# The call's other preparation of the second attention: one projection matmul for both rope parts, weights split beside the first feed-forward network, key copies on SyncE's queue

### What does this kernel compute?

```python
x = x + _layernorm(_L0_attn_ref(_layernorm(x), Wq, bq, Wk, bk, Wv, bv, Wo, bo))
x = x + _layernorm(_L0_ffn_ref(_layernorm(x), w1, w2, w3))     # sigmoid(x1) * x2, ternary weights
x = x + _layernorm(_L1_attn_ref(_layernorm(x), wq, wk, wv, wo))
x = x + _layernorm(_L1_ffn_ref(_layernorm(x), w_gate, w_up, w_down))

def _L1_attn_ref(x, wq, wk, wv, wo):
    q, k, v = x @ wq, x @ wk, x @ wv          # 32, 8 and 8 heads of 8
    q, k = _apply_rope(q, cos, sin), _apply_rope(k, cos, sin)
    # x_even * cos - x_odd * sin, x_even * sin + x_odd * cos
    scores = q @ k.T / HEAD_DIM ** 0.5        # causal
    return (softmax(scores) @ v) @ wo
```

### Which lines change?

The weights and the pair-swapped weights of the second attention lie side by side in one buffer, so one matmul makes both into 128 rows; VectorE multiplies once with a table of 128 rows, and a float32 matmul with a folding matrix adds the two halves in PSUM. The copies of the keys' high parts are transfers of SyncE's queue, and the early query stacks are GpSimd's. GpSimd's normaliser without a root has 14 awaited steps for 18 and now also serves the first chunk of `e_norm`. Each subtraction of the weight split waits for a finished hidden block. On VectorE the second chunk's addition comes ahead of the first chunk's low parts.

```diff
         done(pool.tensor_scalar(of(self.sd), of(self.sd), -0.5, self.SEED, ALU.mult, ALU.add))
         done(pool.tensor_copy(of(self.guess).bitcast(I32), of(self.sd)))
-        done(pool.tensor_scalar(of(self.ratio), of(self.ratio), -0.5, None, ALU.mult))
-        for n in range(3):
+        for last in range(2):
             done(pool.tensor_tensor(of(self.factor), of(self.guess), of(self.guess), ALU.mult))
             done(pool.tensor_tensor(of(self.factor), of(self.factor), of(self.ratio), ALU.mult))
-            done(pool.tensor_scalar(of(self.factor), of(self.factor), 1.5, None, ALU.add))
-            done(pool.tensor_tensor(of(self.rstd if n == 2 else self.guess), of(self.factor), of(self.guess), ALU.mult))
-        done(pool.tensor_tensor(of(self.sd), mean, of(self.rstd), ALU.mult))
+            done(pool.tensor_scalar(of(self.sd), of(self.factor), *((0.375, -1.25) if last else (-0.703952253, 1.68191409)), ALU.mult, ALU.add))
+            if last:
+                done(pool.tensor_tensor(of(self.sd), of(self.factor), of(self.sd), ALU.mult))
+                done(pool.tensor_scalar(of(self.sd), of(self.sd), 1.875, None, ALU.add))
+            done(pool.tensor_tensor(of(self.rstd if last else self.guess), of(self.sd), of(self.guess), ALU.mult))
+        pool.tensor_tensor(of(self.sd), mean, of(self.rstd), ALU.mult).then_inc(self.product_ready, 1)
+        pool.wait_ge(self.product_ready, g + 1)
         pool.tensor_scalar(of(self.shift), of(self.sd), -1.0, None, ALU.mult).then_inc(self.norm_ready, 1)
 
...
-    e_norm = Moments(c, f"{name}_e", by_chunk, ctx, 0 if following else 1)
+    e_norms = [Moments(c, f"{name}_e{ch}", [group], ctx, 0 if following else 1, ch == CHUNKS - 1) for ch, group in enumerate(by_chunk)]
...
         if following:
-            c.keep_clock(pe, 1, 14)
-            turn_pairs(pe, 0, f_scaled, f_lo, f_turned)
-            c.keep_clock(pe, 1, 6)
+            turn_pairs(pe, 0, f_scaled[0], f_lo, f_turned)
+            c.keep_clock(pe, 1, 20)
             pe.wait_ge(f_lo, GRP)
             following.project(pe, 0)
+            turn_pairs(pe, 1, f_scaled[1], f_lo, f_turned)
             following.project(pe, 1)
-            turn_pairs(pe, 1, f_scaled, f_lo, f_turned)
+            following.rope_sum(pe, 0)
             pe.wait_ge(f_lo, GRP * CHUNKS)
             following.project(pe, 2)
+            following.rope_sum(pe, 1)
             following.project(pe, 3)
-            pe.wait_ge(e_added, NT)
+            following.rope_sum(pe, 2)
+            following.rope_sum(pe, 3)
+            pe.wait_ge(e_added[1], TPC)
             following.values(pe, 0)
             following.values(pe, 1)
...
         else:
-            f_norm.root(act, 0)
-            e_norm.root(act, CHUNKS - 1)
-            f_scaled.scalar(act, 0)
+            f_norms[0].root(act, 0)
+            f_scaled[0].scalar(act, 0)
             high_pairs(act, 0, in_chunk, f_turned, f_hi)
-            f_norm.root(act, 1)
-            f_scaled.scalar(act, 1)
+            e_norms[1].root(act, 0)
+            f_norms[1].root(act, 0)
+            f_scaled[1].scalar(act, 0)
             high_pairs(act, 1, in_chunk, f_turned, f_hi)
             following.high(act, 0)
-            following.copy_keys(act, 0)
             following.high(act, 1)
-            following.stack_early(act)
             following.high(act, 2)
             following.high(act, 3)
-            following.copy_keys(act, 1)
             following.values_out(act, 0)
             following.values_out(act, 1)
...
-        if following:
-            e_norm.normaliser(dve, 0)
-            dve.wait_ge(entry_shifted, TPC)
-            add_scaled(dve, e_norm, f_norm, 0, made_tile, x_tile, e_added)
...
         else:
+            dve.wait_ge(entry_shifted, TPC)
+            add_scaled(dve, e_norms[0], f_norms[0], 0, made_tile, x_tile, e_added[0])
+            f_norms[0].normaliser(dve, 0)
+            f_scaled[0].vector(dve, 0)
             e_variance(CHUNKS - 1)
-            f_norm.normaliser(dve, 0)
-            f_scaled.vector(dve, 0)
-            e_norm.normaliser(dve, CHUNKS - 1)
+            e_norms[1].normaliser(dve, 0)
+            dve.wait_ge(r_shifted, TPC)
+            add_scaled(dve, e_norms[1], f_norms[1], 0, made_tile, x_tile, e_added[1])
             low_pairs(dve, 0, in_chunk, f_hi, f_lo)
-            dve.wait_ge(r_shifted, TPC)
-            add_scaled(dve, e_norm, f_norm, CHUNKS - 1, made_tile, x_tile, e_added)
-            f_norm.normaliser(dve, 1)
-            f_scaled.vector(dve, 1)
+            f_norms[1].normaliser(dve, 0)
+            f_scaled[1].vector(dve, 0)
             following.rotate(dve, 0)
             low_pairs(dve, 1, in_chunk, f_hi, f_lo)
             following.rotate(dve, 1)
             following.low_keys(dve, 0)
             following.rotate(dve, 2)
             following.low_queries(dve, 0)
+            following.rotate(dve, 3)
             following.stack_queries(dve, 0, 0)
-            following.rotate(dve, 3)
-            following.rope_sum(dve, 3)
             following.low_keys(dve, 1)
             following.low_queries(dve, 1)
...
@@ -1686,28 +1693,30 @@
             r.y_norm.normaliser_without_root(pool, 0)
             following.prepare_values(pool)
             r.x_norm.normaliser_without_root(pool, 0)
+            following.prepare(pool, hid_lo, ST + 1, 0, 1)
+            e_norms[0].normaliser_without_root(pool, 0)
+            following.prepare(pool, hid_lo, ST + 3, 1, 4)
             pool.wait_ge(r.y_norm.norm_ready, 1)
             add_shift(pool, r.y_norm, range(TPC, 2 * TPC), x_tile, r.x_scaled, r_shifted)
-            following.prepare(pool)
-            pool.wait_ge(entry_shifted, TPC)
-            pool.wait_ge(r_shifted, TPC)
+            pool.wait_ge(e_norms[0].norm_ready, 1)
+            add_shift(pool, e_norms[0], range(TPC), x_tile, f_scaled[0], shifted)
+            pool.wait_ge(e_norms[1].norm_ready, 1)
+            add_shift(pool, e_norms[1], [TPC, TPC + 1], x_tile, f_scaled[1], shifted)
+            pool.wait_ge(shifted, TPC + 2)
+            following.stack_early(pool)
+            add_shift(pool, e_norms[1], [TPC + 2, TPC + 3], x_tile, f_scaled[1], shifted)
         else:
             pool.wait_ge(r.y_norm.norm_ready, 1)
             add_shift(pool, r.y_norm, range(TPC), x_tile, r.x_scaled, shifted)
-        if following:
-            pool.wait_ge(e_norm.norm_ready, 1)
-            add_shift(pool, e_norm, range(TPC), x_tile, f_scaled, shifted)
-
-            pool.wait_ge(e_norm.norm_ready, 2)
-            for m, tiles in enumerate(((0, 1), (2,), (3,))):
-                following.rope_sum(pool, m)
-                add_shift(pool, e_norm, [TPC + i for i in tiles], x_tile, f_scaled, shifted)
 
     def sync(sp):
         if following:
             sp.wait_ge(*entered.contexts_made)
             following.sync(sp)
             for ch in range(CHUNKS):
+                if ch == CHUNKS - 1:
+                    following.copy_keys(sp, 0)
+                    following.copy_keys(sp, 1)
                 sp.wait_ge(shifted, TPC * ch + TPC)
                 for i in range(TPC * ch, TPC * ch + TPC):
                     following.take_own(sp, order[i])
...
-        widths = {"k": self.ROWS, "ks": self.ROWS, "q": D, "qs": D, "v": self.ROWS, "o": D}
+        widths = {"k": 2 * self.ROWS, "q": 2 * D, "v": self.ROWS, "o": D}
...
-        self.rope_tab = sb("rope_tab", [self.ROWS, 4, S])
+        self.rope_tab = sb("rope_tab", [2 * self.ROWS, 2, S])
+        self.fold = sb("fold", [P, self.ROWS])
...
-        for n, buf in self.raw.items():
-            sp.dma_start(buf[:, :, :], self.ins[f"L1_attn_w{n}"].rearrange("(k p) o -> p k o", p=P)).then_inc(self.loaded, 16)
-        sp.dma_start(self.rope_tab[:, :, :], self.ins["rope1"].rearrange("n p s -> p n s")).then_inc(self.loaded, 16)
+        for swapped, tail in enumerate(("", "s")):
+            rows = slice(swapped * self.ROWS, (swapped + 1) * self.ROWS)
+            sp.dma_start(self.raw["k"][:, :, rows], self.ins[f"L1_attn_wk{tail}"].rearrange("(k p) o -> p k o", p=P)).then_inc(self.loaded, 16)
+            to = self.raw["q"][:, :, :].rearrange("p k (j n) -> p k j n", j=self.J)
+            of = self.ins[f"L1_attn_wq{tail}"].rearrange("(k p) (j n) -> p k j n", p=P, j=self.J)
+            for k in range(KT):
+                sp.dma_start(to[:, k, :, rows], of[:, k, :, :]).then_inc(self.loaded, 16)
+        for n in "vo":
+            sp.dma_start(self.raw[n][:, :, :], self.ins[f"L1_attn_w{n}"].rearrange("(k p) o -> p k o", p=P)).then_inc(self.loaded, 16)
+        for swapped in range(2):
+            sp.dma_start(self.rope_tab[swapped * self.ROWS:(swapped + 1) * self.ROWS, :, :],
+                         self.ins["rope1"][swapped::2].rearrange("n p s -> p n s")).then_inc(self.loaded, 16)
...
+        pool.tensor_tensor(self.fold[:, :], self.c.ident[:, 0:self.ROWS], self.c.ident[:, self.ROWS:P], ALU.add).then_inc(self.ones_set, 1)
...
-    def prepare(self, pool):
-
```

(156 more changed lines are left out.)

25 lines of the change are left out of this document (13 added, 12 removed).

### What does the profiler show before the change?

The page is one execution under the profiler, slowest core; times in us unless marked ns, Lnnn a source line. Parts: engine busy times, 40 slices in busy tenths (PEclk is TensorE's granted clock), DMA queues, the critical chain, the costliest instruction groups (busy, mean ns, idle before and its releaser), DMA issues. The chain is left out here.

```text
span 630.4 us, 14263 instructions; the slowest of 8 cores (626.6 to 630.4 us)
## 1 busy us (share of the span) xinstructions
PE 563.8 (89%) x5396; PEld 393.0 (62%) x5396; DVE 525.1 (83%) x1007; ACT 423.5 (67%) x788; POOL 435.4 (69%) x407
## 2 busy tenths in 40 slices
PE   6987999999999999999999898778878679999896
PEld 5655777777777777676676676564446534444385
DVE  5988899998999999999999999787477977777255
ACT  4898788888879778788787776624423525656543
POOL 0499999999999998898998972056923380893010
PEclk8999999999999999999999999989878959999999
DMA  8855676665665656664664456770000013000000
GB/s 236 219 137 101 127 121 109 137 114 115 126 119 119 123 109 127 112 115 100 129 113 85 86 109 113 121 149 11 2 1 8 10 68 107 29 2 1 1 1 18
DMA packets 165397, 57.21 MB, mean 91 GB/s; under 512 B 155537, under 2 KB 161746, under 8 KB 165330
## 3 DMA queue, kind: packets, MB, share of 16 engines
q1 hardware_dynamic: 165330, 56.31, 44.1%
HBM read 18.00 MB, written 0.26 MB: 29 GB/s over the span
## 5 line engine op out<-in xcount | busy, mean ns | idle before, releaser
L805 PE MATMUL psum<-a_pt,a_v_hi 128*128 128x128 f16 x1152 | 112.2, 219 | 4.7 <-DMA a_pt<-a_halves_big 4.3
L1104 DVE TENSOR_REDUCE a_nmax<-psum 128x1 f32<-128x1024 f32 (+7 forms) x128 | 95.8, 750 | 13.1 <-PE psum L789 12.4
L805 PE MATMUL psum<-a_pt,a_v_lo 128*128 128x128 f16 x576 | 101.4, 219 | 0.0
L805 PEld LDWEIGHTS psum<-a_pt,a_v_hi 128*128 128x128 f16 x1152 | 92.4, 98 | 13.1 <-issue 5.2
L608 POOL TENSOR_TENSOR a_swp<-a_swp,a_sin 128x512 f32<-128x512 f32 x60 | 80.4, 1340 | 12.8 <-ACT a_swp L913 12.8
L616 POOL TENSOR_TENSOR a_rope<-a_swp,a_cosd 128x512 f32<-128x512 f32 x60 | 86.1, 1435 | 3.8 <-issue 0.4
L957 ACT ACTIVATE psum<-psum,a_nmax 128x1024 f32<-128x1024 f32 (+1 forms) x64 | 58.6, 915 | 15.2 <-DVE a_nmax L1104 15.1
L788 PE MATMUL psum<-a_k_hi,a_q_hi 128*128 128x384 f16 (+1 forms) x192 | 62.6, 326 | 3.5 <-POOL a_q_lo L623 1.5
L1099 DVE TENSOR_TENSOR a_halves_big<-psum,a_halves_big 128x1024 f16<-128x1024 f32 (+1 forms) x64 | 64.6, 1009 | 0.1
L788 PE MATMUL psum<-a_k_lo,a_q_hi 128*128 128x384 f16 (+1 forms) x192 | 62.5, 326 | 0.0
L2131 ACT ACTIVATE a_prob<-psum 128x1024 f32<-128x1024 f32 (+3 forms) x64 | 39.3, 652 | 34.5 <-PE psum L2091 22.0
(11 more groups left out here) (324 smaller groups left out, 1650.1 us busy)
## 6 DMA issues: line engine op xcount, KB each, us to landing
a_w_raw<-in_L_attn_Wqkv_dram SPq DMA_DIRECT2D x16, 384.0 KB, 3.5
a_wo_raw<-in_L_attn_Wo_dram SPq DMA_DIRECT2D x1, 2048.0 KB
f_raw<-in_L_ffn_w_dram SPq DMA_DIRECT2D x2, 704.0 KB, 8.5
x<-in_x_dram SPq DMA_DIRECT2D x2, 512.0 KB, 5.7
a_pt<-a_halves_big SPq DMA_TRANSPOSE x64, 4.1
a_pt<-a_halves_small SPq DMA_TRANSPOSE x64, 3.0
a_rope_tab<-in_rope_dram SPq DMA_DIRECT2D x1, 1024.0 KB, 10.2
f_raw<-in_L_ffn_w_gate_dram SPq DMA_DIRECT2D x1, 1024.0 KB, 4.8
```

What stands on the lines that cost most here:

```text
L805: last = pe.matmul(dst, vv[:, b, j, :], turned_block(p, part, j), start=(j == 0 and m == 0), stop=(j == BLOCKS[p] - 1 and m == 2))
L1104: dve.tensor_reduce(nmax[:, b, p:p + 1], scores_row(p), AX.X, ALU.max, negate=True).then_inc(max_done, 1)
```

### How long did it take before?

| | before |
|---|---|
| time, median of 3 | 632.93 us (632.92 to 634.78) |
| profiled execution | 632.16 us, span of the slowest core 630.4 us |
| spans of the cores | 626.6 to 630.4 us |
| mean granted TensorE clock | 0.963 to 0.978 of full speed |
| busy share | PE 89%, DVE 83%, POOL 69%, ACT 67% |

### What happened to the run time?

Faster: a run takes 1.0% less time than it did.

The kernel after takes 628.15 us (median of 4 runs, 627.41 to 628.61), the kernel before 633.86 in the same runs. The ratio is 0.9898, 95% interval 0.9855 to 0.9941: faster by 1.0%. Forecast were 624.5 us and a range of 620 to 628.5; the time lies at the upper edge.

The account below looks back on a forecast made before the run. The prediction took a relay between VectorE, GpSimd, ScalarE and TensorE as the bound; 3.5 + 1.5 + 4 - 1.5 + 1 = 8.5 us gained gave 624.5 us, range 620 to 628.5 in 8 of 10 cases.

Parts of the forecast that it names:

- A stall of 4.5 us and its low clock: Last hidden blocks of the first feed-forward network: spacing GpSimd's weight subtractions saves 2.5 us TensorE idle and 1 us clock, 3.5.
- the normaliser without a root: GpSimd's normaliser in the feed-forward network: its shorter chain without a root gives 1 us.
- the wide one: GpSimd's weight subtraction for the queries: it will still block VectorE once, so the stall counts only 3.5 us.
- The first addition without the wait for ScalarE's root: VectorE's addition at 470.03 follows the last hidden block directly, no longer waiting for ScalarE's root: 1.5 us gained.
- The relay of the projections: Second attention's projections: swapped ones share matmuls, GpSimd's sums become one matmul each, key copies leave ScalarE: 4 us gained.
- The new order: First half's low parts behind second half's addition on VectorE, three copies and two shifts at GpSimd's end: minus 1.5 us.
- the way to the other side: Before the projections: GpSimd copies and late transfers end after VectorE, TensorE drops to half clock, stall moves; about 636 us.

### Why was the prediction right in direction and 3.7 us too low?

The kernel became 1.0% faster (628.15 us for 633.86, ratio 0.9898), and the main cause is the merged projections with the fold on TensorE: from the second half's scaling (VectorE's last step of its normalisation; a half is a chunk of 512 tokens) to the first query selection a core takes 14.74 us for 18.73, and with this part alone and TensorE kept busy all eight cores take 15.2, at a ratio of 0.9891 (0.9811 to 0.9971) to the kernel before. On a typical core the account is, by the events' medians over the eight cores, each counted from the aggregate of the feed-forward network's entry norm on its own core: last hidden low part 3.5 us earlier, first addition another 1.8, then 2.8 lost in that addition and 1.1 on the way to the second half's scaling, 4.0 won in the projections, 1.15 lost at the barrier: 4.3 us. By the spans of the cores, the rest of the gain in time lies on the slowest core, which was 5.7 us behind the median core in 18 executions before and 3.1 in four after; that share is not firm, as it was 4.3 in four executions of the changed kernel with the key copies back on ScalarE. That the time still fell into the forecast range, at its edge, is partly luck: the gain of the stall came by other means, and the losses in the addition and at the barrier had no term.

- **A stall of 4.5 us and its low clock, counted as 3.5 us: this step failed.** The forecast took VectorE's long subtraction beside GpSimd's, TensorE's gap of 4.52 us and the clock of 0.62 behind it for the state of the kernel, but read them from the one core that the page showed. VectorE's subtraction of 5.67 us stood on core 6 alone; the other seven had 2.77 us for two subtractions instead of 1.47 and no such gap, and core 1 ended 0.3 us from core 6 all the same, since core 6 had entered the network 5.9 us earlier. On a typical core the last hidden low part did come 3.5 us earlier, by other means: 1.9 from the normaliser without a root (the scaling of the second chunk begins 15.23 us after the first aggregate for 17.15), counted as 1, and 1.6 from the undisturbed last block, which is what it gained without the six weight subtractions. (The normaliser has 16 instructions for 19, of which 15 are awaited and not 14, as the last product is awaited by a semaphore of its own.) Whether such stalls make the slowest core is not shown: before, 20 of 232 cores were over 5 us behind the median core, and none of them was traced; with the six weight subtractions left out it was 1 of 64, and that kernel took 0.6% less.
- **The first addition without the wait for ScalarE's root, 1.5 us: right at its start and given back at once.** The wait of 1.74 us behind the last block is gone. But GpSimd's subtractions, spaced behind the hidden blocks and behind a normaliser of its own, land on the addition: 5.74 us with its statistics for 2.91. The forecast had let the wide one block VectorE once, yet in the hidden blocks; there was no term for the addition. With these low parts left out the addition took 3.0 us, the first selection came 3.5 us earlier and the ratio to the kernel before was 0.9809 (0.9739 to 0.9879), which overlaps the change's own interval. The Trainium skill's page "SBUF — State Buffer", section "Who interferes with whom", says that a VectorE instruction with two SBUF inputs contends with a GpSimd instruction that reads SBUF, and that the one that comes first holds the shared port for its whole instruction. The addition's case fits that rule: it reads y and x from SBUF and took 2.75 us for two tiles beside a subtraction of 2.33, and 0.87 with GpSimd's subtractions gone.
- **The relay of the projections, 4 us: right, 4.0 measured.** The merged projections and the fold alone give 3.5 where the clock holds. That run moves the second half's transposes ahead of the first query projection too, but that order alone does not do it: with the double projections in that order the cores took 19.87 us. How the 3.5 us divide between the halved matmuls and GpSimd's sums stays open. Key copies off ScalarE give 0.6 (the first selection at 65.49 us with the copies back, 64.90 without).
- **The new order, minus 1.5 us: near in size, 1.1 measured, but by another way, so this step failed too.** The forecast saw the loss in the first half's low parts behind the second half's addition and in the copies and shifts at GpSimd's end. Neither shows in the change: all eight cores take 14.74 us through the projections, and GpSimd's last shift ends at 494.30 us on core 5, ahead of SyncE's last key copy at 495.58. The 1.1 us lie between the first half's statistics and the second half's scaling. There VectorE waits 1.81 us on every core for ScalarE's root of the second half's result norm, which the change puts behind the first half's high parts; before, no core waits for it. These high parts come late, too: the 14 filling matmuls ahead of the first half's transposes now stand behind them, TensorE is idle for 5.61 us, and the transposes take 1.94 us on every core for 1.06 to 1.32. No run put the root or the filler back. But with GpSimd's late subtractions left out, the idle time is 2.65 us, the transposes take 1.06 to 1.94 us by core, and the wait for the root goes with them, from 1.04 to 1.87 us.
- **How the two halves of the change hang together had no term.** Merged projections alone left a gap of 3.1 to 4.3 us before the second half's transposes, where the whole change leaves 0.57; five of eight cores then took 16.8 to 18.0 us, with the granted clock at 0.64 on the slowest, and 12 filling matmuls brought all to 15.2. The normalisers, the spaced split and the new order alone moved the first selection by 0.5 us, the merged projections alone by 2.2, both with the key copies by 5.45: the one lacks room for the double projections, the other loses the clock.
- **No term for the barrier: this step was missing, 1.15 us.** The forecast named late transfers only as the way to the other side. The eight key copies and the second half's own rows share SyncE's queue, 0.59 us an issue in the median, and SyncE is now the last at the barrier: from the first selection to the first row maximum 5.09 us, 3.94 before, 3.68 with the copies back on ScalarE. With the 0.6 us that it gives in the relay, the copies' move alone costs 0.8 us on a typical core; in the time that is inside the intervals (0.9862 for 0.9898).

Open stays what makes one core in twelve lag: no such core was traced, core 6 with its stall ended only about 1 us behind the median core, and the kernel with the merged projections alone, which keeps four subtractions unspaced, had none in 72.

### What carries over to other kernels?

Where the time is that of the slowest of eight cores, look at a stall on all of them before it gets a price: it may be one core's accident, nothing on the others, and on that core it may only use up a lead. Work that is moved off a wait is priced where it lands: the subtractions landed on the next addition, the key copies in the queue that ends the phase, and a root that is moved in one engine's order becomes another's wait. And two parts of a change may each shorten a stretch little alone because each exposes what the other removes, here double projections under a late start and a clock that falls in a freed gap.

### What did the runs show of the hardware?

- The kernel before let VectorE lose to GpSimd in different ways. On core 6 one VectorE instruction begun at 455.74 us ended 0.56 us behind the last of six GpSimd subtractions in a row; on core 1 the two engines shared the time, with 2.77 us for two instructions on VectorE and 1.60 for 1.16 on GpSimd. By the Trainium skill's page "SBUF — State Buffer", section "Who interferes with whom", it would wait for one instruction of GpSimd's; the measurement, six, decides.
- TensorE's clock split the cores of one execution of the kernel with the merged projections alone: after a gap of 3.1 us the eight transposes took 1.94 us on core 5 and after one of 3.42 us 1.06 on core 1. What decides it on a core stays open: the granted clock from 476 to 482 us doesn't sort them (core 1 had 0.85 there and core 0 0.99, and from 482 to 490 us core 1 kept 1.00 and core 0 fell to 0.80).
- In the changed kernel SyncE issues a key copy in 0.59 us (median; 559 to 1047 ns) and it lands 1.9 us later (median), and on core 5 the twelve transfers in one queue take 10 us from the first issue to the last, waits for their data included (487.84 to 498.06).
